# An expert stage in three-part products: the transposes of gathered rows moved two blocks ahead, behind the down products

### What does this kernel compute?

```
gu   = einsum("ech,ehf->ecf", buf, w_gate_up)     # buf: rows gathered for the expert
g, u = split(gu, 2, axis=-1)
act  = silu(g) * u
y    = einsum("eci,eih->ech", act, w_down)        # then weighted and added into the token rows
```

### What does the change do?

On TensorE, step e now runs `gate_up(e)`, `down(e-1)`, `transpose_xe(e+2)`, `transpose_act(e)`; before it ran `gate_up(e)`, `transpose_xe(e+1)`, `down(e-1)`, `transpose_act(e)`. On ScalarE the copy of the transposed rows keeps its place between `silu_gate(e)` and `weigh(e-1)`, but copies block e+2 instead of e+1. On VectorE the low part of the rows is that of block e+2, and stands behind `low_gate_up(e+1, 1)` instead of ahead of it. Step 0 also does block 1.

```diff
 # ScalarE, expert_step(e)
                 silu_gate(e)
-                if_real(act_e, count, e + 1, copy_xeT)
+                if isinstance(e.i, int) and e.off == 0:
+                    copy_xeT(e + 1)
+                if_real(act_e, count, e + 2, copy_xeT)
                 if not isinstance(e.i, int) or e.off > 0:
                     weigh(e + -1, (e + -1).n)
                 if_real(act_e, count, e + 1, split_down)
 # VectorE, expert_step(e)
                 gate_times_up(e)
-                if_real(dve, count, e + 1, lambda b_: (low_xeT(b_), low_gate_up(b_, 1)))
+                if isinstance(e.i, int) and e.off == 0:
+                    low_xeT(e + 1)
+                if_real(dve, count, e + 1, lambda b_: low_gate_up(b_, 1))
+                if_real(dve, count, e + 2, low_xeT)
 # TensorE, expert_step(e)
                 gate_up(e)
-                if_real(pe, count, e + 1, transpose_xe)
                 if not isinstance(e.i, int) or e.off > 0:
                     down(e + -1)
+                else:
+                    transpose_xe(e + 1)
+                if_real(pe, count, e + 2, transpose_xe)
                 transpose_act(e)
 # over_block(b_, j), the second blocks: the same on all three engines
...
```

More of the change, by code:

```diff
@@ L855, in over_block @@
                     silu_gate(b_)
-                with act_e.If((j + 1).n < count):
-                    copy_xeT(b_ + 1)
+                with act_e.If((j + 2).n < count):
+                    copy_xeT(b_ + 2)
                 weigh(b_ + -1, over_expert(act_e, j + -1))
@@ L1379, in over_block @@
                 with dve.If((j + 1).n < count):
-                    low_xeT(b_ + 1)
                     low_gate_up(b_ + 1, 1)
+                with dve.If((j + 2).n < count):
+                    low_xeT(b_ + 2)
                 stand(dve)
@@ L1635, in over_block @@
                     gate_up(b_)
-                with pe.If((j + 1).n < count):
-                    transpose_xe(b_ + 1)
                 down(b_ + -1)
+                with pe.If((j + 2).n < count):
+                    transpose_xe(b_ + 2)
                 with pe.If(j.n < count):
```

### Where does the old version spend its time?

How to read it: one execution, slowest core, us unless ns; L and a number is a source line. 1 busy time by engine, 2 the same in 40 slices (tenths; PEclk the granted TensorE clock), 3 DMA queues, 4 the chain that set the end, 5 groups by cost and what they waited for, 6 DMA issues and landing times.

```text
span 472.5 us, 7801 instructions
## 1 busy us (share of the span) xinstructions
PE 384.9 (81%) x1820; PEld 290.5 (61%) x1820; DVE 364.1 (77%) x784; ACT 275.1 (58%) x443; POOL 173.6 (37%) x284
## 2 busy tenths in 40 slices
PE   0789959999999999965359999999999999999100
PEld 0564428777778777744237777777777777766000
DVE  1672586889989998877759999899989999887022
ACT  2551013565556654453438998888888899886100
POOL 5100011534444443332073654465455456322200
PEclk9999979999999999987559999999999999999855
DMA  7997105527733211111129999999999999993499
GB/s 227 341 315 266 40 0 179 183 72 212 205 93 92 68 46 47 46 48 35 36 56 298 325 377 361 331 347 376 323 351 373 377 332 355 368 297 53 67 410 348
DMA packets 49529, 102.47 MB, mean 217 GB/s; under 512 B 6636, under 2 KB 7276, under 8 KB 49361
## 3 DMA queue, kind: packets, MB, share of 16 engines
q1 hardware_dynamic: 42604, 90.61, 54.3%
q0 software_dynamic: 6752, 11.15, 11.4%
q10 hardware_dynamic: 132, 0.27, 0.2%
HBM read 88.40 MB, written 19.32 MB: 228 GB/s over the span
## 4 chain that ended last, share of the span: by engine, by line
PE 31%; DVE 6%; DMA 5%; issue 5%; ACT 3%; SPq 1%; ACTq 0%; POOLq 0%; DVEq 0%
PE bank L1591 18%; PE bank L1615 8%; DMA ring<-odd_sums 3%; PE bank L1575 3%; PE bank L1600 2%; ACT w_hi L801 2%; DVE w_lo L1329 1%; DMA sums<-xt,row_idx 1%; DVE m_lo L1324 1%; DVE xn L1318 1%; DVE w_lo L1324 1%; DMA small<-token_rows,slot_row 1%; SPq L478 1%; ACT xnT L813 1%; DVE ring L1388 0%
## 5 line engine op out<-in xcount | busy, mean ns | idle before, releaser
L1324 DVE TENSOR_TENSOR w_lo<-ring,w_hi 128x1024 fp32r<-128x1024 f32 x38 | 46.3, 1220 | 3.3 <-DMA small<-token_rows,slot_row 3.3
L1329 DVE TENSOR_TENSOR w_lo<-ring,w_hi 128x1024 fp32r<-128x1024 f32 x37 | 45.0, 1216 | 0.0
L1324 DVE TENSOR_TENSOR m_lo<-ring,m_hi 128x1024 fp32r<-128x1024 f32 x36 | 43.9, 1219 | 0.8 <-ACT m_hi L795 0.8
L801 ACT CAST w_hi<-ring 128x1024 fp32r<-128x1024 f32 x37 | 38.4, 1039 | 0.0
L795 ACT CAST w_hi<-ring 128x1024 fp32r<-128x1024 f32 x38 | 38.1, 1056 | 0.0
L795 ACT CAST m_hi<-ring 128x1024 fp32r<-128x1024 f32 x36 | 36.1, 1056 | 1.5 <-DMA ring<-in_L_ffn_w_gate_up_dram 1.3
L568 POOL DMA_INDIRECT small<-token_rows,slot_row x24 | 29.5, 1229 | 12.5 <-issue 12.5
L687 ACT ACTIVATE x<-xt,nm_x,rs_x 128x1024 f32<-128x1024 f32 x12 | 14.9, 1242 | 30.9 <-POOL nm_x L541 30.9
L1428 PE MATMUL bank<-w_hi,xT 128*128 128x512 f32 x96 | 28.9, 448 | 1.2 <-ACT xT L655 1.2
L1339 DVE TENSOR_TENSOR xnT_lo<-bank,xnT 128x256 fp32r<-128x256 f32 x37 | 15.7, 425 | 16.6 <-ACT xnT L813 16.5
L1529 PE MATMUL bank<-ring 128*128 128x512 f32 x64 | 28.2, 594 | 0.0
(11 more groups left out here) (249 smaller groups left out, 1045.6 us busy)
## 6 DMA issues: line engine op xcount, KB each, us to landing
ring<-in_L_ffn_w_gate_up_dram SPq DMA_DIRECT2D x37, 1024.0 KB, 8.2
ring<-in_L_ffn_w_down_dram SPq DMA_DIRECT2D x37, 512.0 KB, 10.2
xt<-in_x_dram SPq DMA_DIRECT2D x51, 64.0 KB
sums<-h SPq DMA_DIRECT2D x12, 256.0 KB, 2.0
odd_sums<-h SPq DMA_DIRECT2D x12, 256.0 KB, 5.2
token_rows<-xf SPq DMA_DIRECT2D x11, 272.0 KB, 2.2
ring<-sums SPq DMA_DIRECT2D x4, 736.0 KB, 8.3
ring<-odd_sums SPq DMA_DIRECT2D x4, 736.0 KB, 9.5
```

The costliest lines, as they stand in the source:

```text
L801: act_e.copy(wdn_hi[u], wdn[w]).then_inc(wdn_hi_ready, 1)
L1324: dve.tensor_tensor(wgu_lo[u][:, half, :], wgu[w][:, half, :], wgu_hi[u][:, half, :], ALU.subtract).then_inc(wgu_lo_ready, 1)
L1329: dve.tensor_tensor(wdn_lo[u], wdn[w], wdn_hi[u], ALU.subtract).then_inc(wdn_lo_ready, 1)
```

### How long did it take before?

| | before |
|---|---|
| median of 3 runs | 473.65 us (473.33 to 474.61) |
| the profiled execution, its own time | 474.23 us |
| its span in the trace | 472.5 us |
| PE busy (share of the span) | 384.9 us (81%) |
| VectorE busy | 364.1 us (77%) |
| ScalarE busy | 275.1 us (58%) |
| PE busy from 260 to 400 us | 19.35 to 19.99 of each 20 us |
| granted TensorE clock in that stretch | 1.00 |

### What did the forecast say?

The prediction took a two-block loop through TensorE, ScalarE and VectorE to bound the expert stage. About 0.5 us more in each of 18 turns, about 9 us less a little for vanished waits, gave 482 us, range 475 to 487.

### What happened to the run time?

The kernel now needs 1.6% more time.

| | before | after |
|---|---|---|
| median of 6 runs each | 473.76 us (472.99 to 475.13) | 481.77 us (479.96 to 482.80) |
| the profiled execution, its own time | 474.23 us | 479.96 us |
| its span in the trace | 472.5 us | 478.3 us |
| PE busy | 384.9 us | 383.3 us |
| VectorE busy | 364.1 us | 363.8 us |

The ratio of the runs is 1.0161, with a 95% interval of 1.0136 to 1.0187. The engines did the same work in the same busy time; what grew is waiting. The expert stage of the profiled execution is 7.5 us longer. It began 1.1 us earlier, and what follows it was 0.6 us shorter, so the span grew by only 5.8 us; this execution is also the fastest of its six.

A forecast was written before the change was run, and what follows sets the result against it.

The forecast's parts named there:

- The bound: Expert stage: no single engine bounds it; a loop through TensorE, ScalarE and VectorE does, 10.43 us per turn of two blocks.
- The cause: On ScalarE, the row copy ahead of `weigh` must wait for transposes now behind `down`, delaying `weigh` by about 0.5 us.
- The size of one turn: Loop of two blocks: the 0.59 us row copy, a little of it overlapped, adds about 0.5 us.
- The sum: Expert stage: 0.5 us for each of 18 turns, about 9 us more, less a little for waits that go.
- the deduction for waits: Off the about 9 us: a little, unsized, for waits that `weigh` and TensorE no longer have.
- Nothing to absorb it: VectorE already waits for ScalarE's copy of the products, so it cannot absorb the delay of about 0.5 us.
- The other side: ScalarE's delay is hidden and the 0.44 us `down` gains shortens every turn: about 466 us; chance of faster 0.10.

### Why was the prediction right in direction and size, and where its terms missed?

**The bound: a loop, not an engine. Right for about half of the stage.** The prediction said that the expert stage repeats a loop over two blocks: `down` on TensorE, `weigh`, the split of the down weights and the copy of the products on ScalarE, low parts and `silu * up` on VectorE, then product transposes and the next `gate_up` but one. In the kernel before, the chain of waits ran through this loop in 82 of the 154 us from 254 to 408 us. In the other 72 us it stayed on TensorE; from 362 to 408 us two blocks took 10.2 us that way, where a turn of the loop took 10.10 to 10.43 us. So TensorE's own work and the loop were level, and "no single engine is the bound" was too strong. It didn't harm the forecast: the change made the loop the longer of the two, and with it the chain runs through ScalarE in every turn from 258 to 408 us. The busy time of TensorE's matmuls, VectorE and ScalarE stayed within 1.6 us (TensorE 384.9 and 383.3 us), and the kernel still took 8.0 us more. The Trainium skill ("Trainium Kernel Development and Optimization", Performance Expectations) calls matmul busy time a bad metric for the distance to roofline, because matmuls are pipelined. The traces agree: TensorE showed 118.5 us busy from 260 to 380 us in the kernel before, and yet 4% more matmul records (580, 558 before) fitted into those 120 us once only TensorE's part of the change was made.

**The cause: ScalarE's row copy ahead of `weigh`. Right, and shown.** The prediction said that the copy would have to wait for transposes that now stand behind `down`, and that `weigh` and all that follows would start later by it. ScalarE's idle time ahead of the copy went from 8.0 to 35.7 us. Exchanging the copy and `weigh` on ScalarE, with nothing else of the change altered, brought 481.77 us to 474.99 us. Putting the transposes ahead of `down` again, still two blocks ahead, brought it to 474.5 us, where the kernel before took 473.86 us beside it. So the main cause of the loss is that one order on ScalarE; working two blocks ahead costs nothing that can be resolved, and the kernel with TensorE's new order alone is 0.5% faster. The Trainium skill ("PSUM — Partial Sum Buffer", Engine vs sequencer instructions) says that ScalarE's queue is strictly first in, first out. The trace agrees: `weigh` had its input from `down` at 344.00 us, and stood behind a copy that began at 344.47 us.

**The size of one turn: somewhat too large.** The prediction put the copy at about 0.5 us for each turn of two blocks, a little less for waits that go. Over the same 14 turns the turn grew by 0.41 us, from 10.31 to 10.72 us. The copy itself was sized well: it holds ScalarE for 0.48 us before `weigh` starts. What the prediction named but gave no size is the wait that went: before, `weigh` started 0.02 to 0.22 us after the end of `down`, and now the copy starts 0.02 to 0.03 us after the end of the transposes. In one turn compared piece by piece, from TensorE's end to the start of the split of the down weights, 0.71 us became 1.08 us: 0.48 us of copy came in, 0.11 us of wait went, and from the start of `weigh` to the split it is 0.58 us in both.

**The sum: nearly right.** 18 turns of 0.41 us are 7.4 us, where the prediction had about 9, less a little. The expert stage of the profiled execution grew by 7.5 us, the medians by 8.0 us, inside the interval of 6.4 to 8.9 us that the ratio gives. That the forecast of 482 us came within 0.3 us of 481.77 us is in part luck: the deduction for waits was never given a size, and the interval alone is 2.5 us wide.

**Nothing to absorb it: right.** The prediction said that VectorE already waited for the copy of the products. Its idle time there rose from 16.6 to 23.1 us, and TensorE's ahead of the product transposes from 1.1 to 11.0 us. The transposes were meant to fill a small gap of TensorE; the gap became larger.

**The other side: its gain was overstated.** The prediction gave about 466 us if the delay on ScalarE were hidden. With TensorE's order changed and ScalarE and VectorE left as before, so that the copy never waits, the kernel took 471.54 us, 2.3 us less than the kernel before. The step that failed is that a gain of 0.44 us would be kept in each turn through the whole stage. Until the 28th block each turn did gain about 0.36 us, with TensorE's work alone filling the chain from 253 to 366 us, and the lead reached 4.8 us. Then the gate and up weights came late: ScalarE waited 7.0 us for them after 360 us, 1.3 us before, and three blocks later the lead was 1.8 us. The prediction had counted no wait for weights there.

### What carries over to other kernels?

When a step on one engine is moved behind another, look at the orders of the engines that consume it: a consumer that stands ahead of the critical step in a fixed order drags the critical step along, even if its own result isn't needed for two blocks. Here that made the kernel 8.0 us slower. Moving the consumer with the producer, the copy behind `weigh`, took it back to 474.99 us, about the time before. Leaving the copy a step later than its transposes, when its input has long been there, gave 471.54 us, faster than before. Before counting on a shorter loop, work out what the next bounds are: here TensorE without a gap, and the supply of weights through the ring. And follow the chain of waits through the whole stage, as two turns of it showed a loop where other turns showed TensorE alone.

### What did the runs show of the hardware?

By the chain of waits, ScalarE took up the row copy 0.02 to 0.03 us after the end of the transposes in the turns from 258 to 408 us of the changed kernel. In the kernel before it took up `weigh` 0.02 to 0.03 us after the end of `down` in the first three turns on the loop (253.92 to 253.94 us in the first), but 0.12 to 0.22 us after it in the five from 289 to 352 us (341.82 to 341.95 us in one). In those five the chain holds further steps of ScalarE's instruction stream between the two. So the late start isn't a fixed price of `weigh`; what makes it come and go stays open, as no run isolated it.
